# A two-layer attention, expert and gather kernel: the last pair of the first attention, the first transposed scores and the work of the last stage in another order

**Profiler page.** The page is one execution under the profiler, slowest core; times in us unless marked ns, Lnnn a source line. Parts: engine busy times, 40 slices in busy tenths (PEclk is TensorE's granted clock), DMA queues, the critical chain, the costliest instruction groups (busy, mean ns, idle before and its releaser), DMA issues.

```text
span 798.6 us, 29128 instructions
## 1 busy us (share of the span) xinstructions
PE 712.8 (89%) x10994; PEld 569.0 (71%) x10994; DVE 618.7 (77%) x1803; ACT 337.6 (42%) x711; POOL 379.7 (48%) x647
## 2 busy tenths in 40 slices
PE   5678469999999999999999999999987999886984
PEld 4557447888888888888888888877665666654763
DVE  4687555788888878887888788887896999887772
ACT  5666323444444434443444444434544555543200
POOL 2788633253545354535453545344343455455334
PEclk9886589999999999999999999999999999999896
DMA  8777500000000000000000000000114223222001
GB/s 284 231 231 228 193 2 2 3 3 2 4 2 3 2 4 3 3 2 3 3 3 3 3 4 3 9 9 23 62 35 121 71 83 95 81 67 70 14 31 56
DMA packets 24655, 40.98 MB, mean 51 GB/s; under 512 B 3855, under 2 KB 16793, under 8 KB 24267
## 3 DMA queue, kind: packets, MB, share of 16 engines
q1 hardware_dynamic: 23096, 37.13, 14.2%
q0 software_dynamic: 704, 1.71, 0.7%
q10 hardware_dynamic: 726, 0.30, 0.1%
HBM read 30.60 MB, written 8.91 MB: 49 GB/s over the span
## 4 chain that ended last, share of the span: by engine, by line
PE 69%; DVE 14%; issue 6%; POOL 5%; ACT 4%; DMA 1%; POOLq 0%; SPq 0%; ACTq 0%; DVEq 0%
PE ps L490 7%; PE ps L484 7%; PE ps L492 6%; PE ps L491 6%; PE ps L684 6%; PE ps L626 4%; DVE mx L1490 4%; PE ps L702 4%; PE ps L740 4%; PE ps L742 3%; PE ps L741 3%; PE ps L628 3%; PE ps L627 2%; PE ps L738 2%; PE ps L618 2%
## 5 line engine op out<-in xcount | busy, mean ns | idle before, releaser
L1107 ACT ACTIVATE pT<-ps 128x1024 f32<-128x1024 f32 x96 | 93.1, 1021 | 125.4 <-PE ps L684 125.4
L1490 DVE TENSOR_REDUCE mx<-ps 128x16 f32<-128x2048 f32 x48 | 109.4, 2279 | 1.0 <-PE ps L645 1.0
L2036 POOL TENSOR_TENSOR y<-y,vec 128x256 f32<-128x256 f32 x32 | 23.2, 724 | 170.7 <-DVE y L1264 170.7
L740 PE MATMUL ps<-xh,w_hi 128*128 128x128 bf16 x512 | 99.4, 219 | 0.0
L741 PE MATMUL ps<-xl,w_hi 128*128 128x128 bf16 x512 | 99.3, 219 | 0.0
L742 PE MATMUL ps<-xh,w_lo 128*128 128x128 bf16 x512 | 99.3, 219 | 0.0
L1948 POOL TENSOR_TENSOR rs<-mv,cst 128x1 f32<-128x1 f32 x132 | 27.7, 210 | 109.8 <-DVE mv L1261 97.2
L1950 POOL TENSOR_TENSOR rs<-rs,cst 128x1 f32<-128x1 f32 x132 | 73.2, 555 | 10.4
L490 PE MATMUL ps<-w_hi,hh 128*128 x256 | 69.8, 273 | 0.0
L492 PE MATMUL ps<-w_lo,hh 128*128 x256 | 69.8, 273 | 0.0
L491 PE MATMUL ps<-w_hi,hl 128*128 x256 | 69.8, 273 | 0.0
(11 more groups left out here) (353 smaller groups left out, 2452.6 us busy)
## 6 DMA issues: line engine op xcount, KB each, us to landing
stage<-in_w SPq DMA_DIRECT2D x32, 384.0 KB, 3.7
vec<-in_vec SPq DMA_DIRECT2D x4, 896.0 KB, 5.2
vec<-in_tw SPq DMA_DIRECT2D x12, 256.0 KB, 2.8
ctxc<-in_ctx SPq DMA_DIRECT2D x19, 128.0 KB, 2.4
comb<-x SPq DMA_DIRECT2D x16, 128.0 KB, 1.7
comb<-x1b SPq DMA_DIRECT2D x16, 128.0 KB, 1.9
out<-x SPq DMA_DIRECT2D x16, 128.0 KB, 2.1
ytok<-t SPq DMA_DIRECT2D x14, 128.0 KB, 1.8
```

The source lines that it names most:

```text
L740: mm(dst, w(w_hi, c, j), xh[:, c, :], start=False, stop=False)
L1107: A(pT[:, 8 * a:8 * a + 8, :].rearrange("p h q -> p (h q)"), ps[:, 2 * a:2 * a + 2, :].rearrange("p g k -> p (g k)"), ACT.Exp, scale=SCALE ...
L1490: nc.vector.tensor_reduce(mx[:, :], att.rearrange("p g s k -> p (g s) k"), AX.X, ALU.max, negate=True).then_inc(m_max, 1)
```

**Old kernel.**

| what | value |
| --- | --- |
| time, median of 3 runs (lowest to highest) | 802.12 us (800.11 to 803.22) |
| the profiled execution: its own time, its span | 800.4 us, 798.6 us |
| TensorE busy | 712.8 us, 89% |
| VectorE busy | 618.7 us, 77% |
| GpSimd busy | 379.7 us, 48% |
| ScalarE busy | 337.6 us, 42% |
| TensorE busy from 180 to 300 us | 118.93 of 120 us |
| TensorE busy from 720 to 740 us | 13.41 of 20 us |

**Task.**

```python
x = x + softmax(mask(LN(x) @ ctx.T * 0.25)) @ ctx * KEEP     # first attention, one head
# top 2 of 4 encoder layers for each batch, by a gate over the mean of LN(x)
g = LN(x).mean(1) @ gate_w.T + gate_b
x = x + sum(softmax(g)[e] * encoder_layer[e](LN(x)) for e in top2(g))   # 16 heads, hidden 1024
x = x + causal_attention(LN(x), ctx)                         # 16 heads
# shared part for all tokens, one of 8 experts for 512 picked tokens
y = LN(x)
shared = LN_s(silu(y @ sw1.T + sb1) * (y @ sw2.T + sb2)) @ sw3.T + sb3
out = x + shared.at[picked].set(w0 * shared[picked] + w1 * expert_of_token(y[picked]))
```

**Modification.** SyncE issues four small transfers behind its loop instead of ahead of it, and VectorE uses them one block later. The first block (n = -1) has its transposed scores ahead of the projection of the next q and k. In the first attention the last pair's sum, statistics and roots stand ahead of the last weight blocks on VectorE and GpSimd. One GpSimd weight block moves from b = 14 to b = 15. Among the picked tokens, the last shared products and sums come earlier, and the gather of four tiles is split in two. The dense products of `dense` are as they were.

```diff
@@ -438,18 +438,18 @@
             next_context(6)
             sp.wait_ge(d_gidx, 1)
             sp.dma_start(keys_d.rearrange("o (p t) -> (o p) t", t=MT), ids[:, 4, :]).then_inc(d_keys, 16)
+            with sp.Fori(LOOP_C // 2, LOOP_C_END // 2) as i:
+                for j in range(2):
+                    put_tokens(i * 2 + (j - 1) if j else (i - 1) * 2 + 1)
+                    put_shared((i - 2) * 2 + j)
+                    next_context(i * 2 + (j + 3))
+                    next_weights((i - 1) * 2 + j, j)
             sp.dma_start(pos, pos_d.broadcast_to([128, M])).then_inc(row_in, 16)
             sp.wait_ge(d_zero, 1 + 1)
             for b in (B - 2, B - 1):
                 sp.dma_start(ytok_d[b * S:(b + 1) * S, :], zeros).then_inc(d_zeros, 16)
             sp.wait_ge(d_keys, 16 + 16)
             sp.dma_start(key_row, keys_d.broadcast_to([128, M])).then_inc(row_in, 16)
-            with sp.Fori(LOOP_C // 2, LOOP_C_END // 2) as i:
-                for j in range(2):
-                    put_tokens(i * 2 + (j - 1) if j else (i - 1) * 2 + 1)
-                    put_shared((i - 2) * 2 + j)
-                    next_context(i * 2 + (j + 3))
-                    next_weights((i - 1) * 2 + j, j)
             for b in range(LOOP_C_END, B + 4):
                 if served(b - 1):
                     put_tokens(b - 1)
@@ -814,13 +814,16 @@
                 shift_transpose(m)
                 if attends(n):
                     out_proj(n, None if causal_n else ex(0)[0])
+                if n < 0:
+                    scores_T(m, False)
                 if next_k is not None:
                     pe.wait_ge(qk_split, m + 1)
                     base, e = (None, E) if causal(n + 2) else ex(2)
                     projection_qk(next_k, base, e)
                 if causal_m:
                     mask_columns(m, (1, 2, 3))
-                scores_T(m, causal_m)
+                if n >= 0:
+                    scores_T(m, causal_m)
 
             def picked(i):
 
@@ -995,9 +998,9 @@
             sh_z(B - 1)
             choice(2)
             chosen_hidden(1)
+            sh_out(B - 1, B - 1)
             choice(3)
             chosen_hidden(2)
-            sh_out(B - 1, B - 1)
             for step, t in ((chosen_z, 0), (chosen_hidden, 3), (chosen_z, 1), (chosen_out, 0), (chosen_z, 2),
                             (chosen_out, 1), (chosen_z, 3), (chosen_out, 2), (chosen_out, 3)):
                 step(t)
@@ -1240,8 +1243,8 @@
             choice(1)
             sh_zhi(B - 2)
             hidden_exp(0)
+            sh_zhi(B - 1)
             choice(2)
-            sh_zhi(B - 1)
             for step, t in ((hidden_exp, 1), (choice, 3),
                             (z_hi, 0), (hidden_exp, 2), (z_hi, 1), (hidden_exp, 3), (z_hi, 2), (z_hi, 3)):
                 step(t)
@@ -1367,7 +1370,8 @@
                     if i == 0:
                         dve.wait_ge(x_in2, 16)
                     pair_stats(i + 2)
-                weights_quarter(i)
+                if i + 1 < PAIRS:
+                    weights_quarter(i)
                 if i == 3:
                     dve.wait_ge(b1_hi, 1)
                     for c0, width, rows_f in b1f:
@@ -1381,9 +1385,11 @@
                     for slot in range(2):
                         nc.vector.memset(v2[slot][:, :, HD:HD + 1], 1.0).then_inc(vones_ready, 1)
             stats(x[:, 0:D], 0, 0, y_stats, y_var)
+            pair_x(PAIRS - 1)
+            dve.wait_ge(a_gveps, 2 * PAIRS - 4)
+            gate_stats(PAIRS - 1)
             gate_means(PAIRS - 3)
-            pair_x(PAIRS - 1)
-            gate_stats(PAIRS - 1)
+            weights_quarter(PAIRS - 1)
             dve.wait_ge(y_rstd, 1)
             normalized(y[:, :], x[:, 0:D], 0).then_inc(y_ready, 1)
             gate_means(PAIRS - 2)
@@ -1797,8 +1803,8 @@
                 block_c(b, b % 2)
                 if b == LOOP_C:
                     nc.vector.memset(zeros, 0.0).then_inc(d_zero, 1)
-                if b in (LOOP_C_END, LOOP_C_END + 1):
-                    i = b - LOOP_C_END
+                if b in (LOOP_C_END + 1, LOOP_C_END + 2):
+                    i = b - LOOP_C_END - 1
                     dve.wait_ge(row_in, 32)
                     ts(pick[:, i, :].rearrange("p (t k) -> p t k", k=128), key_t, cst[:, C_PICK + i:C_PICK + i + 1], None,
                        ALU.is_equal).then_inc(d_pick, 1)
@@ -1917,18 +1923,18 @@
             weights_of_two()
             for t in range(2):
                 last_of_equal(t)
+            sh_sum(B - 2)
+            sh_zlow(B - 1)
             mask_tokens(2)
             gated(0)
-            sh_sum(B - 2)
             gated_norm(0)
+            sh_sum(B - 1)
             mask_tokens(3)
-            sh_zlow(B - 1)
             gated(1)
             mask_z(0)
             gated_norm(1)
             last_of_equal(2)
             gated(2)
-            sh_sum(B - 1)
             mask_z(1)
             gated_norm(2)
             last_of_equal(3)
@@ -1977,17 +1983,21 @@
 
             pair_roots(0)
             pair_roots(1)
-            for i in range(PAIRS):
+            for i in range(PAIRS - 1):
                 weights_low(i, 0)
                 if i + 2 < PAIRS:
                     pair_roots(i + 2)
                 weights_low(i, 2)
                 if i > 0:
                     gate_roots(i - 1)
-                if i == PAIRS - 1:
-                    rstd(0, 1, y_var, y_veps, y_rstd)
-                    gate_roots(i)
                 weights_low(i, 3)
+            gate_roots(PAIRS - 2)
+            rstd(0, 1, y_var, y_veps, y_rstd)
+            pool.wait_ge(a_gm, 2 * PAIRS - 4)
+            gate_roots(PAIRS - 1)
+            weights_low(PAIRS - 1, 0)
+            weights_low(PAIRS - 1, 2)
+            weights_low(PAIRS - 1, 3)
             pool.wait_ge(g_ready, 1)
             pool.wait_ge(wc_hi_ready, 1)
             for c in range(0, W_CAUS, LOWC):
@@ -2073,7 +2083,7 @@
                 pool.wait_ge(s_out, b * 16 + 16)
                 tt(fin[:, :], acc[:, :], at(b), ALU.add).then_inc(s_sum, 1)
 
-            def block_c(b, slot, ex=None, weights=None, tokens=False):
+            def block_c(b, slot, ex=None, weights=False, tokens=False):
                 n = b + UNITS
                 if served(b - 1):
                     rstd(1, b + (A1 - 1), s_var, s_veps, s_rstd)
@@ -2092,8 +2102,10 @@
                     gather((0, 1), 2 * D, 3 * D, ytok_d, d_gather)
                     sh_sum(b - 4)
                     gather((2, 3), 2 * D, 3 * D, ytok_d, d_gather)
-                if weights is not None:
-                    tw(*weights)
+                if b == B - 1:
+                    tw(b - 1 - LOOP_C, (b - 1 - LOOP_C) % 2)
+                if weights and not tokens:
+                    tw(b - LOOP_C, (b - LOOP_C) % 2)
                 if served(b - 4) and not tokens:
                     sh_sum(b - 4)
                 if served(b + 3):
@@ -2120,7 +2132,7 @@
 
             for b in range(1, B):
                 c = b - LOOP_C
-                block_c(b, b % 2, base_of(UNITS + b - 3) if b < 3 else None, (c, c % 2) if 0 <= c < TCHUNKS else None, b == B - 2)
+                block_c(b, b % 2, base_of(UNITS + b - 3) if b < 3 else None, 0 <= c < TCHUNKS, b == B - 2)
             rstd(1, B - 1 + A1, s_var, s_veps, s_rstd)
             for b in (B - 3, B - 2):
                 rstd(3, b + A1, s_gvar, s_gveps, s_grs)
@@ -2139,12 +2152,12 @@
                 pool.wait_ge(d_gg, t + D1)
                 tt(z, z, tvec[:, U_EB:U_EB + HM], ALU.add).then_inc(d_z, 1)
                 if t == 0:
-                    sh_sum(B - 2)
-                if t == 2:
                     sh_sum(B - 1)
                     pool.wait_ge(s_comb, 16 * B)
                     pool.wait_ge(s_shared, 16 * (B + 1))
-                    gather(range(MT), 0, 2 * D, comb_d, d_gshared)
+                    gather((0, 1), 0, 2 * D, comb_d, d_gshared)
+                if t == 1:
+                    gather((2, 3), 0, 2 * D, comb_d, d_gshared)
             pool.wait_ge(d_sidx, 1)
             pool.wait_ge(s_out, 16 * (B + 1))
             for t in range(MT):
```

**Forecast.** The prediction took TensorE to bound the attention blocks between 120 and 580 us. Its terms 4.0 + 1.6 + 3.9 + 1.0 + 8.5 = 19.0 us off 802.1 gave 783 us, between 777 and 791.

**Effect.** New time over old: 0.9831, so faster.

The changed kernel takes 788.03 us (median of 4, 787.19 to 788.53), the kernel before beside it 801.36 us. The ratio is 0.9831 (95% interval 0.9808 to 0.9854); by the medians it is 13.3 us less. The profiled execution took 788.02 us with a span of 786.2 us, 12.4 us less than before.

What follows compares the result with a forecast made beforehand.

Steps and rivals of the forecast that it cites:

- The last stage: Last stage: sync queue's wait for zeros moved behind the loop saves 3.9 us; a GpSimd weight block off the path, 1.0 us.
- one GpSimd weight block off the path: Last stage: one GpSimd weight block leaves the path to the last normalization, 1.0 us less.
- The tail: After the last block: gathers split between the first two tiles leave later roots free, together 8.5 us less.
- The term of the slow clock: Tail: TensorE, little busy from 775 to 785 us, then works at granted clock 0.52 to 790 us; 1.5 us less.
- The front: First attention: last pair's statistics and roots run ahead; gate chain, selection, first q and k projection start about 4.0 us earlier.
- The first scores: First block: scores swapped ahead of a q and k projection; exponentials start 2.6 us earlier, next block gets about 1.6 us.
- The premise that the blocks from 120 to 580 us carry any gain through: Attention blocks between 120 and 580 us: bound by TensorE, so time won before or after them counts in full.
- The way to the other side: Tail and last stage: GpSimd waits for last block's store, token stores held back 3.9 us; about 806 us; slower 0.02.

**Why the prediction was right in its direction and its range, and which steps missed.**

The time fell by 13.3 us, to 788.03 us, inside the forecast range of 777 to 791 us, but 5 us above the forecast 783 us. The whole measured gain comes from two places. First, SyncE's queue no longer stands at a wait for zeros ahead of the token stores: with that wait behind SyncE's loop, and the small moves beside it, the kernel before took 6.1 us less (ratio 0.9924). Second, GpSimd's gathers no longer stand in a row of four over the roots that TensorE waits for: with the earlier sums and the split gathers alone the kernel before took 7.5 us less (ratio 0.9906). Together this is 13.6 us by the ratios and 11.8 us by the medians. The two parts at the front were forecast to give 5.6 of 19.0 us and gave next to nothing: with them put back to the old order the changed kernel took 787.73 us and with them 788.03 us. The range held because its upper end left 8 us for such a miss, not because every step was right.

- **The last stage, forecast 3.9 us for the sync queue and 1.0 us for one GpSimd weight block off the path: the first right, the second right in part.** The stall of 3.94 us that VectorE had behind the sync queue vanished whole: SyncE had waited 17.7 us for the zeros, and the token store behind that wait was issued at 604.16 us, with the new order at 592.62 us. Ten blocks of this stage (from VectorE's 38th to its 48th maxima over the scores) became 5.1 us shorter in the trace. Of this 0.5 us each came from the block behind the stall and from the place that the first pick (VectorE's comparison of token keys, 1.16 us) had left, which the forecast did not name. The weight block shows behind these ten blocks. From the last maxima to TensorE's next transposes it was 10.72 us before, 9.86 us with this part alone and 10.32 us in the changed kernel, so 0.9 and 0.4 us. With this part alone the end got none of it: from the last maxima to the end it was 86.78 us where it had been 86.58.
- **The tail, forecast 7.0 us idle and 1.5 us of slow clock: right in mechanism, too large in size.** From the last maxima to the third tile's last product the time fell by 6.3 us (73.55 to 67.24), nearly all of it idle time of TensorE, and from there to the end by 0.4 us. Four gathers in a row had held GpSimd for more than 5 us over the roots that TensorE waited for. With all four put together again behind the third tile the changed kernel took 790.94 us, and the time from the last maxima to the end was 84.03 us instead of 79.92. The term of the slow clock was the mis-sized one: TensorE still idles 2.96 us ahead of that product, so the product still runs partly at 1.2 GHz (granted clock 0.72 from 775 to 780 us) and takes 5.0 us where it took 5.3.
- **The front, forecast 4.0 us: wrong.** The step that failed is "the gate chain, the selection and the first q and k projection behind it start about 4.0 us earlier", as a gain in the kernel's time. Done alone, the part brought 0.6 us (ratio 0.9992, interval 0.9972 to 1.0012). The order itself does something in every trace: the selection's words come 12.5 to 13.8 us behind the end of the last pair's values in the three traces with the new order and 14.9 to 15.9 us in the five with the old one, 2.6 us less on average. It falls short of 4.0 us partly since two VectorE products that took 0.36 us took 1.27 us beside GpSimd's moved weight blocks. In the profiled execution of the whole change the words came only 0.35 us earlier, because the last pair's values were ready 2.8 us later (84.28 for 81.47 us). Of these, 1.3 us were already there at the last pair's row maxima (78.15 for 76.90 us), and TensorE had a granted clock of 0.50 from 72 to 82 us, where it had been 0.84. Why the times keep nearly nothing of the 2.6 us is open: there is one trace of each kernel, and none of a slower execution of this part.
- **The first scores, forecast 1.6 us: wrong.** The step that failed is "the next block gets about 1.6 us": it got 0.88 us and the block after it none. Done alone the part brought 0.1 us (0.9981 to 1.0018 as a ratio). In these blocks TensorE's granted clock was 0.50, 0.84 and 0.77 from 100 to 130 us, where the kernel before had 0.67, 0.97 and 0.83. That the lower clock is what gave the time back is likely, but no run separates it.
- The premise that the blocks from 120 to 580 us carry any gain through held: what an execution was ahead or behind at VectorE's third maxima over the scores it still was at the 38th, within 0.3 us in all the kernels with one part of the change.
- The way to the other side (GpSimd waiting for the last block's store ahead of the second tile's roots) happened in part: GpSimd waited 2.51 us for that store, but while TensorE was busy, and the roots of the second and third tile started 1.7 and 1.4 us behind their statistics. The delayed token stores held nothing back: the ten blocks took 114.4 us.

GpSimd's timeline of the changed kernel shows that wait, and what limits the tail now:

```profile
755.04 1.09 POOL L2128 DMA_INDIRECT vec<-comb,gidx  x1 [2.51 <-DMA comb<-x1b]
756.43 0.95 POOL L2128 DMA_INDIRECT vec<-comb,gidx  x1 [0.30 <-issue]
...
761.35 1.03 POOL L2128 DMA_INDIRECT vec<-comb,gidx  x1 [0.16 <-issue]
762.69 0.94 POOL L2128 DMA_INDIRECT vec<-comb,gidx  x1 [0.31 <-issue]
...
769.82 0.19 POOL L1954 TENSOR_TENSOR rs<-mv,cst 128x1 f32<-128x1 f32 x1 [2.00 <-DVE mv L1892]
770.09 1.50 POOL L1956 TENSOR_TENSOR rs<-rs,cst 128x1 f32<-128x1 f32 x1
```

TensorE's 2.96 us are two waits. One of 1.25 us is for the third tile, whose roots stand behind the second pair of gathers. The other, of 1.71 us, is for the fourth tile, whose roots wait for VectorE, which does the fourth search for repeated tokens (765.89 to 768.5 us) ahead of that tile's statistics. Whether another order there would win the rest was not tried.

**What to carry to other kernels.**

A stage at full TensorE load passes a gain through. But a gain ahead of it can't be read from one trace when it is no larger than the spread of that trace's start: two executions of code that is the same up to the tail started 2.9 us apart here. Many executions decide it, and also whether it reaches the end at all. Look in an in-order queue for a wait that guards something far behind (the zeros here) and that stands ahead of stores that free a buffer now. Count an indirect gather as work of the engine that issues it, and keep several in a row away from small operations that the busiest engine waits for.

**What the runs showed of the hardware that was not expected.**

- GpSimd and VectorE stretch each other's small operations. The third tile's root (128x1, power) took 0.55 us before; the third and the fourth tile's took 1.65 and 1.50 us in the changed kernel, where they overlap VectorE's masking product of 1.23 us. GpSimd's timeline before, then VectorE's of the changed kernel:

```profile
768.33 0.55 POOL L1950 TENSOR_TENSOR rs<-rs,cst 128x1 f32<-128x1 f32 x1
```

```profile
763.93 1.23 DVE L1903 TENSOR_TENSOR w_hi<-w_lo,w_hi 128x2048 bf16<-128x2048 bf16 x1
...
769.95 1.22 DVE L1903 TENSOR_TENSOR w_hi<-w_lo,w_hi 128x2048 bf16<-128x2048 bf16 x1
```

  In the other direction two VectorE products of 128x64, 0.36 us before, took 1.26 us at 90.51 us while GpSimd subtracted weight blocks from 88.18 to 93.44 us. The Trainium skill says in "SBUF — State Buffer", section "SBUF: two separate sides", that the two engines share one pair of ports as an exclusive lock for a whole instruction, and that a VectorE operation with two SBUF inputs takes part against a GpSimd operation that reads SBUF. The trace agrees: both roots end 0.42 us behind the end of VectorE's product, at 765.58 and 771.59 us.
- The start of the encoder blocks wanders. VectorE's first maxima over the scores stand at 104.11 and at 101.18 us in two kernels whose code is the same up to the tail, while the granted clock from 72 to 82 us was 0.50 in the one and 0.84 in the other. The five traces with the old order at the front start closer together, from 104.34 to 105.15 us, though one of them had a granted clock of 0.66 there. The Trainium skill says in "TensorE: Matmul & The Clock Gate", section "What's actually happening", that the lower clock is the default and activity releases it; the trace of before agrees, with 0.50 from 780 to 785 us, where TensorE was busy 0.47 us. The slower start shows it less plainly: in the changed kernel from 72 to 82 us TensorE was busy 9.69 of 10 us, and the granted clock was 0.50.
- The old order of the sync queue cost an uneven time. The block behind the stall took 11.7, 12.0, 13.6 and 13.7 us in the four traces with the old order and 11.4 us in all four with the new one. Whether single executions spread less with the new order is not shown. The 24 executions of the kernel before ran from 799.5 to 806.1 us. The four kernels with the new order ran over 1.3, 2.1, 3.4 and 4.2 us, but in only 4, 4, 5 and 6 executions.
